# Column sums of a graph mask in four 32-column products over quarters of the nodes, instead of two 64-column products over halves

**Trace summary.** How to read it: one execution, slowest core, us unless ns; L and a number is a source line. 1 busy time by engine, 2 the same in 40 slices (tenths; PEclk the granted TensorE clock), 3 DMA queues, 4 the chain that set the end, 5 groups by cost and what they waited for, 6 DMA issues and landing times.

```text
span 1142.8 us, 18069 instructions
## 1 busy us (share of the span) xinstructions
PE 1106.4 (97%) x7057; PEld 462.2 (40%) x7057; DVE 985.8 (86%) x582; ACT 903.6 (79%) x1196; POOL 69.1 (6%) x96
## 2 busy tenths in 40 slices
PE   6899999999999999999999999999999999999997
PEld 2333433343334333443344344434443444444443
DVE  6899799989998998799888987898789878788785
ACT  3888688878887888788887887787878787797761
POOL 4000000100010001000100000000000000120000
PEclk9999999999999999999999999999999999999999
DMA  9899899989997999789968986797769772988871
GB/s 370 298 400 424 356 343 399 392 340 372 398 386 269 368 391 351 278 322 395 378 243 314 410 319 241 287 400 281 259 245 381 289 253 92 398 288 302 296 264 60
DMA packets 48675, 367.25 MB, mean 321 GB/s; under 512 B 7344, under 2 KB 8464, under 8 KB 32208
## 3 DMA queue, kind: packets, MB, share of 16 engines
q10 hardware_dynamic: 30096, 307.77, 70.1%
q1 hardware_dynamic: 14288, 47.98, 11.5%
q0 software_dynamic: 4208, 10.36, 2.5%
HBM read 317.82 MB, written 47.19 MB: 319 GB/s over the span
## 4 chain that ended last, share of the span: by engine, by line
PE 66%; DVE 20%; ACT 5%; DMA 5%; issue 3%; ACTq 1%; DVEq 0%
PE l L483 23%; DVE deg_acc L1037 11%; PE rank L467 10%; PE tot L452 6%; PE part L510 6%; PE rank L668 6%; DVE mask L1023 5%; PE part L668 5%; DMA codes<-code 4%; PE part L467 2%; ACT code L761 2%; PE e L531 2%; PE e L556 1%; ACT w_direct L756 1%; PE e L525 1%
## 5 line engine op out<-in xcount | busy, mean ns | idle before, releaser
L483 PE MATMUL l<-adj,h_all 128*64 128x512 f32 x2048 | 527.8, 596 | 11.5 <-DVE h_all L982 10.2
L1037 DVE TENSOR_TENSOR deg_acc<-deg_acc,adj 128x4096 f32<-128x4096 f32 x117 | 517.0, 4418 | 0.0
L1023 DVE TENSOR_SCALAR mask<-adj 128x3072 bf16<-128x3072 f32 x128 | 224.9, 1757 | 90.5 <-PE rank L467 71.0
L756 ACT ACTIVATE w_direct<-rank 128x512 int16<-128x512 f32 x288 | 168.3, 600 | 69.9 <-PE rank L467 65.7
L467 PE MATMUL rank<-mask,here 128*64 128x512 bf16 x928 | 179.1, 386 | 8.9 <-ACT w_direct L756 4.9
L761 ACT ACTIVATE code<-part 128x1024 uint8<-128x1024 f32 x152 | 155.2, 1021 | 36.9 <-PE part L467 35.4
L483 PEld LDWEIGHTS l<-adj,h_all 128*64 128x64 f32 x2048 | 144.5, 138 | 83.8 <-issue 21.1
L713 ACT ACTIVATE mask<-adj 128x512 bf16<-128x512 f32 (+1 forms) x181 | 145.6, 805 | 2.2 <-DMA adj<-adj_t 2.2
L467 PE MATMUL part<-mask,here 128*64 128x512 bf16 x608 | 118.2, 386 | 1.0 <-ACT code L761 0.7
L467 PEld LDWEIGHTS rank<-mask,here 128*64 128x64 bf16 x928 | 51.9, 109 | 156.0 <-ACT code L761 52.8
L510 PE MATMUL part<-w_direct,support 128*64 128x512 bf16 x768 | 114.9, 379 | 0.0
(11 more groups left out here) (169 smaller groups left out, 836.4 us busy)
## 6 DMA issues: line engine op xcount, KB each, us to landing
adj<-adj_t ACTq DMA_DIRECT2D x126, 2048.0 KB, 10.4
codes<-code ACTq DMA_DIRECT2D x80, 512.0 KB, 11.7
adj<-codes SPq DMA_DIRECT2D x45, 512.0 KB, 5.2
mask<-codes SPq DMA_DIRECT2D x17, 512.0 KB, 5.5
code<-codes SPq DMA_DIRECT2D x9, 512.0 KB, 5.4
deg_acc<-codes SPq DMA_DIRECT2D x9, 512.0 KB, 4.5
adj<-adj_t SPq DMA_DIRECT2D x2, 2048.0 KB, 11.3
mask<-before SPq DMA_DIRECT2D x256, 4.0 KB
```

Of the source, the lines that this page charges most:

```text
L483: ins = nc.tensor.matmul(l0_ps[halves[c], :], h_all[:, place(tau), :], adj[:, n % SLOTS, cols], start=tau == 0, stop=True, skip_group_chec ...
L756: nc.scalar.activation(w_direct[:, k % 2, cols].bitcast(I16), rank_ps[:, cols], ACT.Relu, bias=bias, scale=CODE_UNIT).then_inc(relu_done, 1)
L1023: nc.vector.tensor_scalar(mask[:, n % RING, OWN_TILE + 1:, :].rearrange("p k i -> p (k i)"), adj[:, n % SLOTS, (OWN_TILE + 1) * STRIP:], 0 ...
L1037: nc.vector.tensor_tensor(deg_acc[:], deg_acc[:], adj[:, n % SLOTS, :], ALU.add).then_inc(deg_added, 1)
```

**Old kernel.**

- time, median of 3 runs: 1146.81 us (1144.51 to 1147.84)
- profiled execution, its own time: 1144.9 us
- span of its profile: 1142.8 us
- TensorE (PE) busy: 1106.4 us, 97%
- VectorE (DVE) busy: 985.8 us, 86%
- ScalarE (ACT) busy: 903.6 us, 79%
- GpSimd (POOL) busy: 69.1 us, 6%
- HBM traffic: 319 GB/s over the span

**Task.**

```python
# layer 0
h = relu(layernorm(x))
neigh = adj @ h / (adj.sum(1, keepdims=True) + 1)
x = x + concatenate([h, neigh], -1) @ W.T
# layer 1
h = relu(layernorm(x))
support = h @ weight
mask = adj != 0
rank = cumsum(mask, axis=1)
deg = rank[:, -1:]
k = minimum(deg, 100)
pos = rank - (deg - k)
w = mask * where(pos > 0, 0.5 ** (k - pos), 0)
x = x + w @ support + bias
```

**Patch.**

`tot` is read in quarters. A strip's 1024 nodes are four quarters of 256, each of which has 32 partitions of `tot`; the strip's 64 tiles are two segments of 32, each of which has 256 columns of the bank. For each tile there are four products of 32 columns over 256 nodes instead of two of 64 columns over 512. Where a strip's second segment begins, four products set its counts to all but the first row of the last tile of the first segment, and four more, in the next group, carry the counts of the first segment in. The copy of the counts takes 256 columns instead of 512, and the rows go to the mask by four small DMAs instead of two. In groups that are not direct (and not the first of a strip) the sums and the copy of counts stand behind the second tile, not the third. The rows that have no tile of their own (`rank_v`, `support_v`) are laid out in the same way: two VectorE steps a strip, and eight products of 256 columns over 64 rows at the strip's end of the last stage, where two of 512 over 128 rows were.

```diff
+QUAD = STRIP // 4
+SEG = 32
...
+    def totals_at(n):
+
+        if n < 3:
+            return 3 if n < 2 else 2
+        return 2 if is_direct(n) or n % groups == 0 else 1
...
+        def counted(n):
+
+            seg = n % groups // seg_groups
+            return slice(seg * QUAD, (seg + 1) * QUAD)
...
             def put_before(n):
 
                 sp.wait_ge(before_ready, n + 1)
-                for c in range(2):
-                    row = F * c + n % groups * GROUP
-                    sp.dma_start(mask[0:1, n % RING, :, chunks[c]], before[row:row + GROUP, n % RING, :]
+                first = n % seg_groups * GROUP
+                for q in range(4):
+                    row = SEG * q + first
+                    sp.dma_start(mask[0:1, n % RING, :, nodes[q]], before[row:row + GROUP, n % RING, :]
                                  ).then_inc(before_in[n % RING], 16)
...
+                if n % groups == seg_groups:
+
+                    for q in range(4):
+                        nc.tensor.matmul(tot_ps[quads[q], counted(n)], carry[:, q, :], before[:, (n - 1) % RING, :],
+                                         start=False, stop=True, skip_group_check=True)
                 for k in range(GROUP):
-                    tau = n % groups * GROUP + k
+                    tau = n % seg_groups * GROUP + k
                     matrix = later_z if k == OWN_TILE else later
-                    for c in range(2):
-                        ins = nc.tensor.matmul(tot_ps[halves[c], :], matrix[:, tiles - 1 - tau:2 * tiles - 1 - tau],
-                                               mask[:, n % RING, k, chunks[c]], start=tau == 0, stop=True,
+                    for q in range(4):
+                        ins = nc.tensor.matmul(tot_ps[quads[q], counted(n)], matrix[:, SEG - 1 - tau:2 * SEG - 1 - tau],
+                                               mask[:, n % RING, k, nodes[q]], start=n % groups == 0 and k == 0, stop=True,
                                                skip_group_check=True)
+                if n % groups == seg_groups - 1:
+                    for q in range(4):
+                        ins = nc.tensor.matmul(tot_ps[quads[q], counted(n + 1)], not_first[:],
+                                               mask[:, n % RING, GROUP - 1, nodes[q]], start=True, stop=True, skip_group_check=True)
                 ins.then_inc(totals_done, 1)
...
-                    if k == totals_at and n + 2 < total:
+                    if k == totals_at(n) and n + 2 < total:
                         totals(n + 2)
...
-                    for c in range(2):
-                        ins = nc.tensor.matmul(o_ps[s % 2][c], support_v[:, c, :], w_v[:, s, :].bitcast(BF16), start=False,
-                                               stop=True, skip_group_check=True)
+                    for half in range(2):
+                        for odd in range(2):
+                            for c in range(2):
+                                ins = nc.tensor.matmul(o_ps[s % 2][c][:, odd * QUAD:(odd + 1) * QUAD],
+                                                       support_v[halves[c], half, odd, :],
+                                                       w_v[halves[c], s, half * QUAD:(half + 1) * QUAD].bitcast(BF16), start=False,
+                                                       stop=True, skip_group_check=True)
...
-                nc.scalar.activation(before[:, n % RING, :], tot_ps[:], ACT.Identity, bias=before_bias[:, 0:1]
+                nc.scalar.activation(before[:, n % RING, :], tot_ps[:, counted(n)], ACT.Identity, bias=before_bias[:, 0:1]
                                      ).then_inc(before_ready, 1)
...
-                    if (k, 1) == fetch_at and n + 2 < total:
+                    if k == totals_at(n) and n + 2 < total:
                         fetch_before(n + 2)
...
-            def first_rows(e):
-
+            def first_rows(e, half):
...
-                if g == groups - 1:
-                    first_rows(s)
+                if g % seg_groups == seg_groups - 1:
+                    first_rows(s, g // seg_groups)
```

More of the change, by code:

```diff
@@ L141, in build_program @@
         support = sb("support", [P, tiles, 2 * F], F16)
-        before = sb("before", [P, RING, CHUNK], BF16)
+        before = sb("before", [P, RING, QUAD], BF16)
         adj_v = sb("adj_v", [P, CHUNK], F32)
@@ L145, in build_program @@
         w_v = sb("w_v", [P, strips, CHUNK], I16)
-        support_v = sb("support_v", [P, 2, 2 * F], F16)
+        support_v = sb("support_v", [P, 2, 2, 2 * F], F16)
         neigh_t = sb("neigh_t", [P, CHUNK], F32)
@@ L159, in build_program @@
         here = sb("here", [P, P], BF16)
-        later = sb("later", [P, 2 * tiles - 1], BF16)
+        later = sb("later", [P, 2 * SEG - 1], BF16)
         here_z = sb("here_z", [P, P], BF16)
-        later_z = sb("later_z", [P, 2 * tiles - 1], BF16)
+        later_z = sb("later_z", [P, 2 * SEG - 1], BF16)
+        not_first = sb("not_first", [P, SEG], BF16)
+        carry = sb("carry", [P, 4, SEG], BF16)
         below = sb("below", [P, 1], BF16)
@@ L259, in build_program @@
         chunks = [slice(c * CHUNK, (c + 1) * CHUNK) for c in range(2)]
+        quads = [slice(q * SEG, (q + 1) * SEG) for q in range(4)]
+        nodes = [slice(q * QUAD, (q + 1) * QUAD) for q in range(4)]
+        segments = GROUP * groups // SEG
+        seg_groups = SEG // GROUP
+        assert segments == 2
+        def counted(n):
+            seg = n % groups // seg_groups
+            return slice(seg * QUAD, (seg + 1) * QUAD)
         temps_at = (0, 8, 16, 0, 16)
@@ L368, in first_supports @@
                     rows = support[0:1, own(e), :].rearrange("p (t half) f -> p half t f", half=2)[:, half]
-                    for c in range(2):
-                        pool.dma_start(support_v[F * c + row:F * c + row + TILES // 2, c, :], rows).then_inc(support_v_in, 16)
+                    for q in range(4):
+                        at = SEG * q + row % SEG
+                        pool.dma_start(support_v[at:at + TILES // 2, row // SEG, q % 2, :], rows).then_inc(support_v_in, 16)
             def diagonal(t, value, base):
@@ L387, in _ @@
             for half, value, base in ((0, 0.0, -OWN_TILE - 1), (1, 1.0, -OWN_TILE)):
-                rows = steps_z[:, half, :].rearrange("p (c q) -> p c q", c=2)
+                rows = steps_z[:, half, :].rearrange("p (c q) -> p c q", c=4)
                 compare = ALU.is_ge if half == 0 else ALU.not_equal
                 link(nc.gpsimd.affine_select(out=rows, in_=rows, compare_op=compare, fill=value, base=base,
-                                             pattern=[[-F, 2], [-GROUP, F // GROUP]], channel_multiplier=1))
+                                             pattern=[[-SEG, 4], [-GROUP, SEG // GROUP]], channel_multiplier=1))
             nc.gpsimd.nop().then_inc(consts, 1)
+            link(nc.gpsimd.memset(carry[:], 0.0))
+            link(nc.gpsimd.affine_select(out=carry[:], in_=carry[:], compare_op=ALU.not_equal, fill=1.0, base=1 - SEG,
+                                         pattern=[[-SEG, 4], [0, SEG]], channel_multiplier=1))
             for matrix in (w1, w2, wn, ident, half_ones, support_v):
@@ L409, in _ @@
                 pool.dma_start(bias_col[rows, :], bias.unsqueeze(1)).then_inc(par_in, 16)
+            pool.dma_start(adj_v[:], rows_t[0]).then_inc(adj_v_in, 16)
             pool.wait_ge(wmax_part, 1)
@@ L414, in _ @@
                 if s:
-                    pool.wait_ge(rank_v_ready, s)
-                pool.dma_start(adj_v[:], rows_t[s]).then_inc(adj_v_in, 16)
+                    pool.wait_ge(rank_v_ready, 2 * s)
+                    pool.dma_start(adj_v[:], rows_t[s]).then_inc(adj_v_in, 16)
                 if s > 1:
@@ L458, in rank @@
                 if k == 0 and c == 0:
-                    pe.wait_ge(before_in[n % RING], 32 * (n // RING + 1))
+                    pe.wait_ge(before_in[n % RING], 64 * (n // RING + 1))
                 if last_in_bank(n, k, c):
@@ L609, in _ @@
                 s, g = divmod(n, groups)
-                totals_at = 3 if n == 1 else 2
                 for k in range(GROUP):
@@ L677, in _ @@
                 if g == 0:
-                    pe.wait_ge(support_v_in, 64 * strips)
+                    pe.wait_ge(support_v_in, 128 * strips)
                     pe.wait_ge(w_v_ready, s + 1)
-                    for c in range(2):
-                        ins = nc.tensor.matmul(o_ps[s % 2][c], support_v[:, c, :], w_v[:, s, :].bitcast(BF16), start=False,
-                                               stop=True, skip_group_check=True)
+                    for half in range(2):
[5 more added lines that the diff above has]
+                                                       stop=True, skip_group_check=True)
                     ins.then_inc(l1_done, 1)
@@ L704, in fetch_before @@
                 act.wait_ge(totals_done, n + 1)
-                if n % groups == 2 and n >= groups:
```

(32 more changed lines are left out.)

**Predicted.** VectorE was taken to bound stored groups (6.18 us) and TensorE alone direct ones. From 1146.8 us, 20.6 for direct groups and 1 for the copy came off, 3 was added: about 1129, predicted as 1130 us (1120 to 1146).

**Outcome.**

| | before | after |
|---|---|---|
| time, median | 1146.81 us (1144.51 to 1147.84) | 1196.08 us (1195.74 to 1204.35) |
| span of the profiled execution | 1142.8 us | 1194.3 us |
| from the first to the last of VectorE's 128 masks | 943.4 us | 984.3 us |
| from the first product of the last stage to the end | 165.0 us | 176.1 us |
| TensorE busy | 1106.4 us, 97% | 1083.6 us, 91% |

The account below looks back on a forecast made before the run.

Parts of the forecast that it names:

- the side: Whole kernel: faster by over 0.3% with chance 0.80, within 0.3% 0.12, slower 0.08.
- The sum itself: Whole kernel: 1146.8, minus 20.6 (direct groups), minus 1 (counts' copy on ScalarE), plus 3 (products and loads), about 1129 us.
- asking for the sums a tile sooner: Stored groups: TensorE may wait for the mask, but has the slack it just gained; no time was counted.
- 3 us for products between segments, products at the strips' ends and weight loads together: Strips: eight products between segments, eight instead of two at the last step, twice the burst's loads and products; 3 us added.
- The saving: Column sums in the 48 direct groups: 0.43 us less for each group, all on the path, 20.6 us.
- four 32-column products run side by side: Column sums: if four products of 256 run side by side, they stream half as long, 0.43 us less a group.
- stored groups would gain nothing: The 80 stored groups: VectorE's 6.18 us stays as the pace, so no gain was counted.
- The strongest way to a slower kernel: Column sums: four short products not overlapping add some 41 us in direct groups, some 57 in stored ones; about 1245 us.

**Why the prediction was wrong.**

The prediction was 1130 us (1120 to 1146); 1196.08 us were measured, and the side was wrong too. (The sum itself, 1146.8 - 20.6 - 1 + 3, is 1128 and not 1129; that changes nothing.)

**Main cause: the early place of the column sums closes a loop between TensorE and ScalarE.** The step that failed was the sentence that asking for the sums a tile sooner may make TensorE wait for the mask in stored groups, but that it has slack for this. It was given no price. Two things were wrong in it. First, the mask that comes last is not VectorE's but ScalarE's, of the group's first tile, which ScalarE makes behind the code of tile 0: in a stored group of the kernel after, it ends at 447.86 and the sums start at 447.95, with TensorE standing still for 0.97 us; VectorE's had ended at 446.29. In the kernel before, ScalarE's mask ended at 165.82 (164.77 + 1.05), 0.2 us ahead of the sums' first weight load and 0.4 ahead of their first product, as in most stored groups:

```profile
164.77 1.05 ACT L713 ACTIVATE mask<-adj 128x1024 bf16<-128x1024 f32 x1
...
166.03 0.12 PEld L452 LDWEIGHTS tot<-mask,later_z 128*64 128x64 bf16 x2 [0.32 <-issue]
...
166.24 0.38 PE L452 MATMUL tot<-mask,later_z 128*64 128x512 bf16 x2
```

So the trace of before had already shown that the sums could not be asked for a tile, 1.3 us, sooner without a wait of about 0.9 us. Second, the slack of one engine doesn't pay for a wait in a loop. The ranks of tiles 2, 3 and the next tile 0 stand behind the sums on TensorE; ScalarE's next code and mask stand behind those ranks; the next sums stand behind that mask. By the timeline: sums 0.55, then 4.17 to the end of the next tile 0's ranks, 1.02 for the code until the mask starts, 1.05 for the mask, and 0.18 in two hand-overs, together the 6.97 us that were measured from sums to sums. With the late place one tile of 1.3 us less stands in the loop, which leaves about 5.7 us (6.0 with the longer sums of the kernel before), and VectorE's 6.18 us hide it. Idle time of TensorE ahead of the sums was 62.2 us in the change and 0.7 us before, and the median distance from one stored group's mask to the next 6.98 us against 6.61.

The runs show it three ways. The kernel before with nothing but the early place took 1210.5 us (against 1147.5), and its stored groups 7.29 us at the median, as sums that are 0.31 us longer in the loop say. The change with the late place took 1169.3 us, 27 us less than the change, the wait was 0.6 us in all, and the stored groups were back at 6.61 us. The change with its early sums but with ScalarE's mask put ahead of the code took 1158.4 us, 38 us less, the wait was 8.1 us, and the stored groups were at 6.61 us too.

**Term that was missing: twice the transfers.** The prediction counted no time for the four row transfers in place of two. SyncE issues them about 0.62 us apart, and in the kernel before with four transfers of half the size, and nothing else, the ranks waited 35.7 us instead of 0.2 us for their rows, and the time was 1173.9 us against 1145.6. In one group of that kernel the last rows were issued at 276.96 and held the ranks until 283.13; the kernel before had issued its last rows 5.7 us ahead of the ranks, in time. How much of such a wait is the later issue and how much a later landing, no run separates. This is one half of why the change with the late place still took 22 us more than the kernel before: its ranks waited 35.3 us, and its strips were 16.9 us longer. The other half is the last stage, 11.8 us longer (both by its profile). In the change itself the wait for rows is only 7.2 us; the likely reason, argued and not tested, is that the groups have become longer and the rows are asked for a tile sooner (the last rows for the ranks at 914.28 were issued at 906.16, 8.1 us ahead). The costs therefore don't add up (63 us for the early place alone and 28 us for the transfers alone, 49 us for the whole change): groups that one wait has made longer hide part of the other.

**The last stage: a second set of transfers without a price.** The prediction took 3 us for products between segments, products at the strips' ends and weight loads together, and did not count the transfers that bring the support rows to their place. The last stage alone grew by 11.1 us. The support rows of the last strip go by eight GpSimd transfers (11.26 us to issue) in place of four (5.65 us), TensorE waits 4.79 us for them, and after that it is granted half its clock, 0.50, until about 1060.5, 4.8 us later. Eight such transfers put into the kernel before took it from 1145.6 to 1155.1 us and its last stage from 165.0 to 175.6 us. The eight products themselves cost little: in most strips they hold TensorE for 0.54 us (0.77 once) where two wide ones took 0.43, with 0.1 us more ahead of them, about 2 us in eight strips.

**The saving was over-sized.** That four 32-column products run side by side was right: sixteen of 256 columns hold TensorE for 0.55 us where eight of 512 took 0.86. The Trainium skill, "TensorE: Matmul & The Clock Gate", section "Measured speedup vs the span model", has side-by-side tiles as the duration of one plus about 4 ns for each further one; this trace agrees for the products inside a burst: four start within 0.01 us, and the next four 0.11 us behind them (0.10 to 0.12), half of the 0.216 of a pair of twice the width. But a direct group became only 0.19 us shorter (7.75 to 7.56), not 0.43. The loss lies at the two ends of the burst, where 64-column and 32-column products meet: 0.09 us ahead of it and 0.12 us behind its last four products. In 48 groups the gain is 9 us, not 20.6. That stored groups would gain nothing was right: with the wait gone their median came back to the 6.61 us of the kernel before, and not below; VectorE's two large operations are 6.18 us of that.

The strongest way to a slower kernel that was named, products that don't overlap, was not what happened.

**What to carry to other kernels.**

Before moving an instruction earlier, look in the trace for the end of every input it waits for, on each engine, and compare that with the new place: the last one counts, here 0.2 us ahead of the first weight load at the old place, on an engine that wasn't thought of. When the moved work stands between two engines that wait for each other, add up the whole loop and compare it with the floor of the other engines; slack of one engine says nothing about it. Count the transfers as well as the bytes when a layout is cut finer: four small ones in place of two turned a wait of 0.2 us into 36 us here, with the same bytes, and eight in place of four a wait of nothing into 5.4 us and a stretch at half clock.

**What the runs showed of the hardware.**

- A burst of 32-column products between 64-column ones has about 0.09 us of extra time ahead of it (ranks at 982.65 hold TensorE for about 0.22 us, the sums start at 982.96) and 0.12 us behind it. The eight products of 256 columns over 64 rows in the last stage, between products over 128 rows, show the same: 0.1 us more ahead (0.31 us from the start of the last product before them, 0.22 in the kernel before), and 0.54 us held where four pairs at 0.11 us make 0.43. Both fit a cost of some 0.1 us at each change of shape; no run changed the shape alone.
- In a standstill of TensorE of 4.79 us and in one of 5.36 us (the kernel before with eight transfers of support rows a strip) the granted clock fell: it averaged 0.78 over the last 4.75 us of the first and 0.82 over the last 4.9 us of the second, was 0.50 (1.2 GHz) right behind them, and was 1.00 again about 5 us after their ends. The standstills of 0.97 us in the stored groups left the clock at 1.00, as the stretch from 911.04 to 918.01 of the change's trace shows.
- Some waits of TensorE of 2 to 4 us for rows of counts also come with a stretch at half clock. Over its strips the change with the late place had TensorE at half clock for 23.9 us, the change 10.2 us and the kernel before 6.8 us, so part of what the transfers cost there may be the clock; this was not separated.
- A wait for a semaphore of ScalarE was listed as "issue": 61.3 us of it ahead of the sums in the change. Putting ScalarE's mask ahead of its code, and nothing else, turned that into 0.8 us.
